# Smaller loads and a reordered start, direct row sends, and later output moments on VectorE, in an attention and expert layer

## The edit

The loads come in smaller pieces and another order: the weights in two halves ahead of the first piece of transposed x, the other pieces of x and transposed x spread over the first batches. Three small loads go to ScalarE's queue. On TensorE the first turn of x and the weight products come ahead of router 0, router 1 stays in batch 0 and routers 2 and 3 go to batches 1 and 2, where they wait for the sum that frees `acc`. The first gate parts go from VectorE to GpSimd, as does the zeroing of `p2`. A `first_body` of its own for batch 0 starts with scores and values ahead of the arguments; row statistics run one batch further ahead. On VectorE `statistics` and `normalise` of the former batch go behind the first and second `products`. GpSimd sends eight row tiles a batch (6 before), from batch 6 on (4 before), directly out of `xn_all`, without a copy. The sort starts later and in more pieces; some loops over batches are unrolled.

```diff
-SENDS, SENT0 = 6, 4
+SENDS, SENT0, ZEROS = 8, 6, 4
+TURNED = 4
 SEND_END = SENT0 - (-NT // SENDS)
-X_TILES = ((0, EARLY), (EARLY, FIRST), (FIRST, 28), (28, NT))
+X_TILES = ((0, EARLY), (EARLY, READY), (READY, 20), (20, 32), (32, 48), (48, NT))
+X_PART = {first: c for c, (first, _) in enumerate(X_TILES)}
...
             tiles(0)
-            for dst, name in ((ident[:], "c_ident"), (gate[:, 0:E], "gate"), (rmsw[:], "rmsw")):
-                sp.dma_start(dst, a[name]).then_inc(gate_in, 16)
-            for dst, name in ((wlog, "wlog"), (zbias, "zbias")):
-                sp.dma_start(dst[:], a[name]).then_inc(wlog_in, 16)
+            sp.dma_start(ident[:], a["c_ident"]).then_inc(gate_in, 16)
+            sp.dma_start(wlog[:], a["wlog"]).then_inc(wlog_in, 16)
+            for k in range(2):
+                sp.dma_start(wstage[:, 2 * k:2 * k + 2], a["w4"][2 * k:2 * k + 2].rearrange("k p d -> p k d")).then_inc(wstage_in[k], 16)
             columns(0)
-            sp.dma_start(wstage[:], a["w4"].rearrange("k p d -> p k d")).then_inc(wstage_in, 16)
-            columns(1)
...
             sp.wait_ge(const_set, CONSTS)
             value_rows(0)
-            sp.wait_ge(mn_full, 4)
             tiles(1)
-            columns(2)
-            columns(3)
+            columns(1)
             tiles(2)
-            for dst, name in ((kP, "c_kP"), (tileid, "c_tile"), (lng, "lng"), (lnb, "lnb")):
-                sp.dma_start(flat(dst), a[name]).then_inc(w_in, 16)
-            for dst, name in ((before, "c_before"), (allones, "c_all"), (eid, "c_eid")):
-                sp.dma_start(flat(dst), a[name].bitcast(BF16)).then_inc(w_in, 16)
+            for dst, name in ((lng, "lng"), (lnb, "lnb")):
+                sp.dma_start(flat(dst), a[name]).then_inc(lng_in, 16)
             load_base(0, 0, False)
             load_base(1, 1, False)
...
             value_rows(1)
+            sp.wait_ge(mn_full, 4)
+            columns(2)
             tiles(3)
+            for dst, name in ((kP, "c_kP"), (tileid, "c_tile")):
+                sp.dma_start(flat(dst), a[name]).then_inc(w_in, 16)
+            for dst, name in ((before, "c_before"), (allones, "c_all"), (eid, "c_eid")):
+                sp.dma_start(flat(dst), a[name].bitcast(BF16)).then_inc(w_in, 16)
             sp.wait_ge(zero_set, 1)
             zero_rows(0)
             body(1, 0, 1, False, False)
+            columns(3)
             body(2, 1, 0, False, False)
+            tiles(4)
             body(3, 1, 1, False, False)
+            tiles(5)
...
                         pe.wait_ge(ln_step, 4 * b - 3)
-                    if n == 0 and first:
-                        pe.wait_ge(logit_out, 4)
+                    if n == 0 and isinstance(b, int) and b < 3:
+                        pe.wait_ge(logit_out, b + 2)
...
                 if H - 1 in heads:
                     mm.then_inc(av_done, 1)

-            def body(b, k, first=False, left=NB, seam=False):
+            def first_body():
+
+                scores(0, 0, 0, True, (0,))
+                r_u(0, 0, (0,))
+                scores(0, 0, 0, True, (1,))
+                r_u(0, 0, (1,))
+                pe.wait_ge(level_in, 32)
+                arguments(0, 0, 0, True)
+                r_gt(0, 1)
+                r_u(0, 0, (2, 3))
+                arguments(0, 0, 1, True)
+                scores(0, 0, 1, True)
+                router(1)
+                arguments(0, 0, 2, True)
+                turn_logits(1)
+                weigh(0, 0, True, range(H // 2))
+                scores(0, 0, 2, True)
+                r_z(0, 1, (0, 1))
+                r_turn(0, "T", 2)
+                weigh(0, 0, True, range(H // 2, H))
...
+                r_logits(0, "DL", 0, "T")
+                weigh(0, 1, True)
+
+            def body(b, k, left=NB, seam=False):

                 c, kn = b + 1, 1 - k
-                rest = not (first or seam)
                 one, two = left >= 1, left >= 2
                 first_heads, last_heads = range(H // 2), range(H // 2, H)
-                if rest:
+                quarter = isinstance(b, int) and b in (1, 2)
+                if not seam:
                     weigh(b - 1, 2, False)
-                arguments(b, k, 0, first)
+                arguments(b, k, 0, False)
                 if not seam:
-                    scores(b, k, 0, first, (0,))
+                    scores(b, k, 0, False, (0,))
                     r_u(b, k, (0,))
-                scores(b, k, 0, first, (1,))
+                scores(b, k, 0, False, (1,))
                 r_u(b, k, (1,))
                 if seam:
                     pe.wait_ge(yx_done, ST)
                 if one:
                     r_gt(b, c)
-                if first:
-                    router(2)
-                arguments(b, k, 1, first)
+                if quarter:
+                    pe.wait_ge(ln_step, 4 * b - 3)
+                    router(b + 1)
+                arguments(b, k, 1, False)
                 r_u(b, k, (2, 3))
-                if first:
-                    turn_logits(2)
-                scores(b, k, 1, first, (0,))
-                scores(b, k, 1, first, (1,))
-                arguments(b, k, 2, first)
-                if first:
-                    router(3)
-                else:
-                    weigh(b, 0, first, first_heads)
-                scores(b, k, 2, first)
-                if first:
-                    turn_logits(3)
+                scores(b, k, 1, False)
+                if quarter:
+                    turn_logits(b + 1)
+                arguments(b, k, 2, False)
+                weigh(b, 0, False, first_heads)
+                scores(b, k, 2, False)
                 if two:
                     r_turn(b, "T", b + 2)
-                if first:
-                    weigh(b, 0, first, first_heads)
                 if one:
                     r_z(b, kn, (0, 1))
                 if two:
                     r_logits(b, "DL", k, "T")
-                weigh(b, 0, first, last_heads)
+                weigh(b, 0, False, last_heads)
                 if one:
                     r_z(b, kn, (2, 3))
-                if isinstance(b, int) and b == 1:
+                if isinstance(b, int) and b == TURNED - 1:
                     ranks()
-                weigh(b, 1, first, first_heads)
-                weigh(b, 1, first, last_heads)
+                weigh(b, 1, False)

             def experts():
...

             pe.wait_ge(gate_in, 48)
             gate_mean()
-            router(0)
             r_turn(None, "T0", 0)
             r_logits(None, "DL0", 0, "T0")
-            turn_logits(0)
-            mn_products()
-            router(1)
+            mn_products(0)
+            mn_products(1)
+            mn_products(2)
             pe.wait_ge(mn_used, 1)
             r_z(None, 0, (0, 1))
+            mn_products(3)
+            pe.wait_ge(gate_ready, 1)
             r_turn(None, "T1", 1)
+            router(0)
             pe.wait_ge(mn_used, 2)
             r_z(None, 0, (2, 3))
             r_gt(None, 0)
-            turn_logits(1)
             r_logits(None, "DL1", 1, "T1")
-            pe.wait_ge(level_in, 32)
+            turn_logits(0)
             pe.wait_ge(mn_used, 4)
-            body(0, 0, first=True)
-            for b in range(1, 4):
+            first_body()
...
                 act.wait_ge(olog_done, b + 1)
                 nc.scalar.activation(orstd[:], orstd[:], ACT.Exp, scale=-0.5).then_inc(orstd_done, 1)

-            def body(b, k, first=False, left=NB, early=False):
+            def first_body():
+                exps(0, 0, 0, True)
+                value_high(1)
+                u_out(0, 3)
+                exps(0, 0, 1, True)
+                logitsT_out(1)
+                deviations(1, EARLY, READY - EARLY)
+                logits_out(1)
+                exps(0, 0, 2, True)
+                act.wait_ge(rstd_done, 2)
+                act.wait_ge(shift_step, 4)
+                normal_rows(EARLY, READY - EARLY)
+                z_out(0, (0, 1))
+                turn(0, "T", 0)
+                z_out(0, (2, 3))
+                logits(0, "DL")
+                deviations(2, READY, FIRST - READY)
+                rms(0, 0, EARLY)
+                rms(1, EARLY, READY - EARLY)
...
+                rms(2, READY, FIRST - READY)
+                rows(0)
+
+            def body(b, k, left=NB, early=False):
                 c, kn = b + 1, 1 - k
                 one, two = left >= 1, left >= 2
+                quarter = isinstance(b, int) and b in (1, 2)
                 if one:
-                    softlog(None if first else b - 1, "DL1" if first else "DL", c)
-                if early and not first:
+                    softlog(b - 1, "DL", c)
+                if early:
                     rows(b)
-                exps(b, k, 0, first)
+                exps(b, k, 0, False)
                 if one:
                     loglam(c)
-                if isinstance(b, int) and b == HALF:
-                    u_out(b, 1)
```

(246 more changed lines are left out.)

73 lines of the change are left out of this document (32 added, 41 removed).

## The program it belongs to

```python
def attention(x):                                    # x = xn, 32 x 256 x 128, 8 heads of 128
    q, k, v = (x @ Wq.T), (x @ Wk.T), (x @ Wv.T)     # each reshaped to b, t, h, 128
    g = -softplus(x @ Wg.T + bg)                     # one gate a head
    lam = softplus((x @ Wdl.T).reshape(b, t, H, 12) + Lparam)
    G = cumsum(g, axis=1)
    decay = exp(G[t] - G[s]) for s <= t, else 0
    lamw[t, s] = lam[t, level(t - s)]                # level: 0 at s == t, else floor(log2(t - s)) + 1
    A = (q @ k.T / sqrt(128)) * decay * lamw
    out = (A @ v).reshape(b, t, 1024) @ Wo.T + x
    return (out - mean(out)) * rsqrt(var(out) + 1e-5) * ln_g + ln_b

def experts(x):                                      # x = xn
    xn = x * rsqrt(mean(x * x) + 1e-6) * rms_w
    logits = xn @ gate_w.T                           # 8 experts
    e = argmax(logits); score = max(softmax(logits))
    return (silu(xn @ W1[e] + b1[e]) @ W2[e] + b2[e]) * score

xn = layernorm(x)
result = xn + attention(xn) + experts(xn)
```

## Baseline

| | |
|---|---|
| time, median of 3 runs | 761.68 us (759.67 to 763.84) |
| profiled execution's own time | 762.86 us |
| its span in the trace | 760.7 us |
| mean granted clock of TensorE | 0.993 |
| TensorE busy | 729.6 us, 96% |
| VectorE, ScalarE, GpSimd busy | 559.6, 546.8, 497.0 us |

### Profiler output for the unedited kernel

How to read it: one execution, slowest core, us unless ns; L and a number is a source line. 1 busy time by engine, 2 the same in 40 slices (tenths; PEclk the granted TensorE clock), 3 DMA queues, 4 the chain that set the end, 5 groups by cost and what they waited for, 6 DMA issues and landing times.

```text
span 760.7 us, 23528 instructions
## 1 busy us (share of the span) xinstructions
PE 729.6 (96%) x6923; PEld 667.0 (88%) x6923; DVE 559.6 (74%) x1312; ACT 546.8 (72%) x1639; POOL 497.0 (65%) x902
## 2 busy tenths in 40 slices
PE   5698999999999999999999999999999999999996
PEld 3477889898888999899999999899999999999985
DVE  5659898888888887875555554877777777878766
ACT  4587788888888887765666666777777777777663
POOL 1213447777777877447777775567777777776675
PEclk9899999999999999999999999999999999999999
DMA  6767436444444433332222221233333333333332
GB/s 255 247 168 189 108 88 177 127 124 123 112 111 111 116 85 86 89 92 72 72 70 70 70 73 44 71 91 96 91 96 103 101 94 99 95 96 103 83 102 66
DMA packets 105175, 81.12 MB, mean 107 GB/s; under 512 B 10024, under 2 KB 95261, under 8 KB 104611
## 3 DMA queue, kind: packets, MB, share of 16 engines
q1 hardware_dynamic: 101027, 71.97, 34.6%
q0 software_dynamic: 4096, 8.53, 4.2%
HBM read 45.67 MB, written 34.80 MB: 106 GB/s over the span
## 4 chain that ended last, share of the span: by engine, by line
PE 76%; DVE 9%; DMA 8%; ACT 3%; issue 3%; SPq 1%; DVEq 0%; ACTq 0%
PE acc L729 17%; PE arg L795 8%; PE misc L595 7%; PE misc L597 6%; PE misc L596 6%; PE arg L701 6%; PE sc L595 5%; PE sc L596 4%; PE sc L597 4%; PE acc L811 4%; PE misc L811 4%; DMA values_by_level<-p 4%; DMA val<-gates_by_part 4%; ACT expo L956 2%; DVE att L1192 2%
## 5 line engine op out<-in xcount | busy, mean ns | idle before, releaser
L956 ACT ACTIVATE expo<-arg,negG 128x128 f32<-128x128 f32 x768 | 209.0, 385 | 51.0 <-PE arg L701 48.1
L729 PE MATMUL acc<-u,att 128*128 128x128 f32 x1536 | 190.4, 277 | 0.1
L729 PEld LDWEIGHTS acc<-u,att 128*128 128x128 f32 x1536 | 180.2, 192 | 0.6 <-ACT logit L907 0.4
L1192 DVE TENSOR_TENSOR att<-sc,expo 128x512 f32<-128x512 f32 x192 | 123.2, 683 | 13.2 <-ACT expo L956 9.3
L1028 ACT ACTIVATE att<-arg,b1t 128x128 f32<-128x128 f32 x284 | 81.1, 369 | 56.5 <-PE arg L795 56.5
L866 ACT CAST z_p<-misc 128x512 fp32r<-128x512 f32 x128 | 75.2, 587 | 52.1 <-PE misc L597 44.8
L1145 DVE TENSOR_TENSOR z_p<-misc,z_p 128x512 fp32r<-128x512 f32 x128 | 85.2, 684 | 19.1 <-ACT z_p L866 18.7
L1473 POOL TENSOR_TENSOR idle<-idle 1x1 f32<-1x1 f32 x192 | 38.0, 198 | 86.6 <-ACT rstd L874 42.1
L595 PE MATMUL sc<-z_p,xT_p 128*128 128x512 f32 x192 | 81.2, 423 | 0.1
L701 PEld LDWEIGHTS arg<-val,level 117*128 117x128 f16 x2144 | 65.8, 96 | 14.4 <-issue 12.7
L595 PE MATMUL misc<-xT_p,m_p 128*128 128x256 f32 x256 | 77.3, 302 | 0.7 <-DVE z_p L1145 0.6
(11 more groups left out here) (170 smaller groups left out, 1659.9 us busy)
## 6 DMA issues: line engine op xcount, KB each, us to landing
values_by_level<-p SPq DMA_DIRECT2D x64, 217.7 KB
val<-values_by_level SPq DMA_DIRECT2D x64, 217.7 KB
rows_by_slot<-rowst SPq DMA_DIRECT2D x4, 1188.0 KB, 7.2
xs<-rows_by_slot SPq DMA_DIRECT2D x71, 66.0 KB, 1.9
y_by_slot<-got SPq DMA_DIRECT2D x71, 64.0 KB, 1.5
out<-base SPq DMA_DIRECT2D x32, 128.0 KB, 1.9
w<-in_xT SPq DMA_DIRECT2D x2, 1024.0 KB, 8.3
wstage<-in_w SPq DMA_DIRECT2D x1, 2048.0 KB, 9.6
```

Source lines behind the costliest of these rows:

```text
L729: mm = nc.tensor.matmul(acc[:, qt, :], att[:, n, h, :], u[:, ks, h * D:(h + 1) * D], start=(h == 0 and n < 2), stop=(h == H - 1 and n != 1))
L956: ins = nc.scalar.activation(expo[:, m, h, :].rearrange("p (a c) -> p a c", a=2), arg[:, :, h, :], ACT.Exp, bias=negG[:, k, ks, h:h + 1])
L1192: nc.vector.tensor_tensor(att[:, n, 4 * half:4 * half + 4, :], sc[:, half], expo[:, m, 4 * half:4 * half + 4, :], ALU.mult).then_inc(mult_ ...
```

## Measured

The edit cost 3.4% of the run time.

The changed kernel takes 786.08 us (784.46 to 787.08, 4 runs) against 760.84 us before, a ratio of 1.034 (95% interval 1.0315 to 1.037): 25 us slower, where 7 us of gain had been forecast.

The account below looks back on a forecast made before the run. TensorE was taken to bound the kernel, with gains only in the prelude and first batches: 4.0 + 1.1 + 1.5 + 1.3 + 1 - 2, about 7 us gained, so 754.5 us, 748.5 to 760.0 in 8 of 10 cases.

Parts of the forecast that it names:

- the steady batches: Batches in which TensorE is busy 50.00 of 50 us: moving VectorE's moments there was to gain nothing.
- the sum that frees the accumulator: Routers 2 and 3 in batches 1 and 2 wait for it behind a product pair: about 1 us each, 2 lost.
- losing case: Later pieces of x leave old gaps, both moved routers wait in full: 3.1 us twice, 768 us; slower had chance 0.09.
- 4.0 us gap of router 2 in batch 0: Router 2's wait before its matmuls in batch 0 goes when routers 2 and 3 leave: 4.0 us gained.
- the low clock behind it: TensorE's granted clock of 0.66 from 30 to 40 us should stay up without the gap: about 1.5 us gained.
- the wait for the logits: Goes from batch 0 along with routers 2 and 3: 1.1 us gained.
- 1.3 us wait for VectorE's value copy in batch 1: Second pair of value products waits for a copy behind the moments; should vanish with moments behind the product: 1.3 us gained.
- turning x before router 0: Starting the turn of x ahead of router 0 saves perhaps 1 us more, an estimate.

## Review

### Why the prediction was wrong

**The main cause: VectorE's sum and moments left a place where they cost nothing for one where the turn of x comes late by them.** The prediction said that TensorE is busy without a gap in the steady part, so that moving VectorE's moments can win little there, and it put the steady batches at nothing, with no price for a loss. That step failed. Moving sum, moments, normalising and ScalarE's root alone, in the kernel before, cost 21.0 us (782.26 against 761.27 us), and putting them back in the changed kernel took 17.3 of its 25 us away. With only normalising and root moved the kernel took 762.79 us, so without the sum and the moments there is next to no loss.

The trace shows the place. Timeline of VectorE in one batch of the second half of the kernel before, whose argument products start at 633.05 (start, duration):

```profile
633.38 0.42 DVE L1207 TENSOR_TENSOR o<-acc,xn_all 128x256 f32<-128x256 f32 x1 [0.98 <-PE acc L729]
...
636.91 0.17 DVE L1182 TENSOR_SCALAR negG<-misc 128x16 f32<-128x16 f32 x1
637.20 1.29 DVE L1192 TENSOR_TENSOR att<-sc,expo 128x512 f32<-128x512 f32 x2
...
639.86 1.29 DVE L1192 TENSOR_TENSOR att<-sc,expo 128x512 f32<-128x512 f32 x2 [0.27 <-ACT expo L956]
...
643.89 0.42 DVE L1145 TENSOR_TENSOR xT_p<-misc,xT_p 128x256 fp32r<-128x256 f32 x1 [1.79 <-ACT xT_p L866]
```

And of the changed kernel, where the batch starts at 637.60:

```profile
639.89 0.69 DVE L1185 COPY u<-misc 128x512 f32<-128x512 f32 x1 [2.93 <-PE misc L606]
641.46 0.17 DVE L1210 TENSOR_SCALAR negG<-misc 128x16 f32<-128x16 f32 x1 [0.88 <-PE misc L692]
641.75 1.29 DVE L1220 TENSOR_TENSOR att<-sc,expo 128x512 f32<-128x512 f32 x2
642.96 0.41 DVE L1235 TENSOR_TENSOR o<-acc,xn_all 128x256 f32<-128x256 f32 x1
...
645.17 1.27 DVE L1220 TENSOR_TENSOR att<-sc,expo 128x512 f32<-128x512 f32 x2
...
648.95 0.42 DVE L1173 TENSOR_TENSOR xT_p<-misc,xT_p 128x256 fp32r<-128x256 f32 x1 [1.03 <-ACT xT_p L894]
```

In both, the first products start 4.15 us after the batch (637.20 - 633.05 and 641.75 - 637.60): what stands ahead of them in VectorE's order, the turned gates, comes from TensorE too late for them to gain by an empty VectorE. So the moved work won nothing there; VectorE now idles 2.93 us for the first value copy and 0.88 us for the gates. The work comes back behind the first products: the second products start 0.76 us later in the batch (7.57 against 6.81 us). In this half of the kernel the loss comes by way of ScalarE: its root, which the move put behind the second exponentials, stands there waiting for the moments, 12 times in 220 us (waits of ScalarE from 530 to 750 us in the changed kernel: total, times, longest):

```profile
ACT orstd L994 <- DVE odev L1231: 5.9, 12, 0.5
```

That holds up the third exponentials and both parts of the turn of x, ScalarE's and VectorE's. The same batches on ScalarE and TensorE, before:

```profile
640.98 2.18 ACT L956 ACTIVATE expo<-arg,negG 128x128 f32<-128x128 f32 x8
643.49 0.37 ACT L866 CAST xT_p<-misc 128x256 fp32r<-128x256 f32 x1 [0.33 <-PE misc L654]
644.70 0.28 PE L595 MATMUL misc<-xT_p,wlog_p 128*104 128x256 f32 x1
```

And after:

```profile
646.52 2.14 ACT L983 ACTIVATE expo<-arg,negG 128x128 f32<-128x128 f32 x8
648.52 0.39 ACT L894 CAST xT_p<-misc 128x256 fp32r<-128x256 f32 x1
649.52 0.34 PE L604 MATMUL misc<-xT_p,wlog_p 128*104 128x256 f32 x1
```

Counted from the start of the batch, the third exponentials start at 8.92 us instead of 7.93, ScalarE's part of the turn at 10.92 instead of 10.44, VectorE's, which waits 1.03 us for it, at 11.35 instead of 10.84, and TensorE's first product on the turned x at 11.92 instead of 11.65. The batch takes 18.21 instead of 17.86 us. With only normalising and root moved, the root has no such wait and the batch stays at 17.86.

In batches 1 to 11 (counted from 0) VectorE also makes the statistics of later rows (1.6 us a batch), and in some a piece of the sort; in batches 3 to 11 of the changed kernel it never idles more than 0.12 us at a time between first and third products. In batch 5 the sort and the row statistics stand right ahead of the turn, from 154.66 to 158.73 us; TensorE stands 2.94 us for the turn, and then runs at a low clock (timeline of TensorE, then two windows of 3 us with PE, PEld, DVE, ACT, POOL busy, PEclk, DMA share, GB/s):

```profile
155.86 0.28 PE L605 MATMUL misc<-xT_p,m_p 128*128 128x256 f32 x1
155.99 0.28 PE L606 MATMUL misc<-xT_p,m_p 128*128 128x256 f32 x1
159.21 0.34 PE L604 MATMUL misc<-xT_p,wlog_p 128*104 128x256 f32 x1 [2.94 <-DVE xT_p L1173]
...
160.89 0.41 PE L605 MATMUL misc<-xT_p,m_p 128*128 128x256 f32 x1
161.11 0.41 PE L606 MATMUL misc<-xT_p,m_p 128*128 128x256 f32 x1
```

```profile
157.00:160.00 3.00, 0.79 (x7) 0.82 (x8) 2.90 (x11) 0.18 (x1) 1.29 (x3) 1.00 0.50 117
160.00:163.00 3.00, 3.00 (x17) 3.00 (x17) 1.96 (x5) 0.88 (x2) 0.00 (x0) 0.55 0.76 230
```

VectorE is busy 2.90 of the 3 us in which TensorE stands: it is the engine that comes last. The sort has its share in this gap: with the moments put back it was still 1.7 us. Behind the gap these products start every 0.21 us (160.89, 161.11) where ahead of it they started every 0.12 us (155.86, 155.99), at a granted clock of 0.55, which is near the lower of the two levels, 1.2 GHz: this gap is paid for twice. The Trainium skill, "TensorE: Matmul & The Clock Gate", section "Wait — 56ns, not 53.3ns?", has matmuls start every N / 1.2 GHz in the slow state, by estimate 0.213 us for 256 columns; the trace agrees. Not every gap cost the clock: it fell as well behind the 2.43 us wait for the turn in batch 4 (0.54 from 138 to 140 us), and stayed at 1.00 behind the 2.30 us of batch 3.

When the row statistics were put behind the turn, on top of the move alone, the time stayed at 783.59 us: the wait on the turn shrank and waits of 12.7 us on the third products came. In that place the row statistics took 3.6 to 3.8 us instead of 1.7 to 2.2, so this does not show how much room VectorE's order has. How much of the early batches' loss goes by way of ScalarE's root stays open too.

**The routers in batches 1 and 2.** The prediction charged them 1 us each for the sum that frees the accumulator. Router 2 waited 3.5 us: the row normalising ahead of ScalarE's exponentials put the first products of batch 1 at 50.24, and the sum came behind them at 51.44:

```profile
46.52 1.64 ACT L915 ACTIVATE xn_all<-xn_all,shift,rstd 128x128 f32<-128x128 f32 x4
...
50.24 1.29 DVE L1220 TENSOR_TENSOR att<-sc,expo 128x512 f32<-128x512 f32 x2 [1.59 <-ACT expo L983]
51.44 0.41 DVE L1235 TENSOR_TENSOR o<-acc,xn_all 128x256 f32<-128x256 f32 x1
```

The forecast's own losing case had 3.1 us for each of two such waits, near this one. Router 3 waited 6.6 us, and for something else. The losing case named the later pieces of x too, but put no price on waiting for one. Router 3's piece of transposed x is loaded behind the queue's work for batch 1, and was issued at 76.21 when TensorE already stood:

```profile
76.21 0.43 SPq L441 DMA_DIRECT2D wstage<-in_xT  x1
...
81.22 1.93 PE L632 MATMUL acc<-wstage,gate 128*32 128x512 f32 x8 [6.55 <-DMA wstage<-in_xT]
```

With that load issued early as well as the moments back, the kernel took 760.91 instead of 768.79 us, so it costs 7.9 us with the clock behind it. With the moved moments still in place only 4.4 us showed (786.08 to 781.68): a second wait for the sum, 1.9 us, came in its place.

**What came as forecast.** The 4.0 us gap of router 2 in batch 0 and the low clock behind it went, the wait for the logits there fell from 1.1 to 0.4 us, and the 1.3 us wait for VectorE's value copy in batch 1 went. But the clock fell behind the new gaps instead (0.66 from 50 to 60 us), and its mean over the span is 0.985 against 0.993. TensorE began the work of batch 0 3.8 us earlier (22.36 against 26.14), with router 1's 1.1 us of matmuls gone from the stretch ahead of it. What turning x before router 0 gives by itself, 1 us by the forecast, no run shows.

**The net gain of the start.** With moments back and the load early, the new start stands alone, with the row sends: 760.91 against 761.27 us, nothing, where the prediction's gains at the start (4.0 for router 2's gap, 1.1 for the logits, 1.5 for the clock and 1 for the turn) add up to 7.6. Batches 0 to 2 keep 12 us (60.0 against 72.1), then batches 3 to 5 take 8.3 us more than before and later ones some more. In batches 3 to 5 of that run TensorE waits 3.5 us for the turn of x (0.8 before) and 3.1 us for gate parts on their way through DRAM (0.2 before), at a mean granted clock of 0.97 (1.00 before). VectorE runs most of the sort there, which before began at the end of batch 0 and ended in batch 3; that the sort is the reason for the first wait was read from the trace and not tried by itself, and the reason for the second is open. That the eight direct sends a batch cost something was not tried either; they begin in batch 6, and with both repairs batches 6 to 14 take 163.7 us against 162.6.

Taken back in this order, the 25.2 us divide into 17.3 for the moved moments (786.08 to 768.79) and 7.9 for the late piece of x (768.79 to 760.91); in the other order it is 4.4 for the piece of x and then 20.8 for the moments.

### What to carry to other kernels

Before moving work of an engine that is not the bottleneck, find in the trace what it waits for at the old place and who waits for it at the new one: work that fills a forced wait is free, and an engine at 74% can still be full in the stretch it moves to. A gapless bottleneck says that the present order works, not that the other engines have slack in every stretch. Where a load is spread out to come later, check it against its first reader, with the queue's own waits ahead of it.

### What the runs showed of the hardware

VectorE's moments became cheaper by the move that cost so much. Groups of VectorE's instructions (busy us, mean ns of one), before:

```profile
L1203 DVE SCALAR_TENSOR_TENSOR odev<-odif,osum 128x2 f32<-128x2 f32 x32 | 18.0, 561 | 1.1
L1200 DVE TENSOR_TENSOR odif<-odif 128x2 f32<-128x2 f32 x32 | 16.8, 525 | 1.1
...
L1197 DVE TENSOR_TENSOR odif<-ostats 128x2 f32<-128x2 f32 x32 | 11.9, 373 | 1.1
```

and after:

```profile
L1225 DVE TENSOR_TENSOR odif<-ostats 128x2 f32<-128x2 f32 x32 | 5.6, 175 | 1.1
L1231 DVE SCALAR_TENSOR_TENSOR odev<-odif,osum 128x2 f32<-128x2 f32 x32 | 5.4, 170 | 1.2
...
L1228 DVE TENSOR_TENSOR odif<-odif 128x2 f32<-128x2 f32 x32 | 5.2, 162 | 1.1
```

These three operations, each on two elements a partition and with two inputs, took two to three times as long at the start of a batch, where GpSimd splits the gates (its five operations of 0.61 to 0.73 us ran from 632.62 to 636.17 in the batch above, the sum and moments from 633.38 to 636.19). There each of the three ended within 0.02 us of a GpSimd operation (634.75, 635.43 and 636.19 against 634.73, 635.42 and 636.17):

```profile
634.36 0.39 DVE L1197 TENSOR_TENSOR odif<-ostats 128x2 f32<-128x2 f32 x1
634.85 0.58 DVE L1200 TENSOR_TENSOR odif<-odif 128x2 f32<-128x2 f32 x1
635.55 0.64 DVE L1203 SCALAR_TENSOR_TENSOR odev<-odif,osum 128x2 f32<-128x2 f32 x1
```

```profile
634.00 0.73 POOL L1486 TENSOR_TENSOR grest<-gsum,grest 8x256 f32<-8x256 f32 x1
634.81 0.61 POOL L1488 TENSOR_TENSOR pg<-grest,consts 8x256 f16<-8x256 f32 x1
635.50 0.67 POOL L1490 TENSOR_TENSOR pg<-grest,pg 8x256 f16<-8x256 f32 x1
```

The Trainium skill, "SBUF — State Buffer", section "SBUF: two separate sides", says that a VectorE operation with two SBUF inputs and a GpSimd operation that reads SBUF lock each other out for a whole instruction; the ends fit it, though no run here took GpSimd's work away. The three account for 30.5 of the 35.1 us by which VectorE's busy time fell, and none of it helped: those microseconds had been spent inside a wait.
